# Narrow projections side by side in array halves, and the stacked v from the transposed v

### Which function is being tuned?

```
xx = shift(x) - x
xw, xa, xg, xk, xv, xr = x + xx * x_w, ...        # token mixing
w  = -softplus(-(w0 + tanh(xw @ w1) @ w2)) - 0.5  # w1 256x64, w2 64x256
a  = sigmoid(a0 + xa @ a1 @ a2)                   # a1 256x64, a2 64x256
g  = sigmoid(xg @ g1) @ g2                        # g1 256x128, g2 128x256
v  = xv @ W_v                                     # 256x256
# then a recurrence over the tokens with state S (64x64 per head)
```

### What does the change do?

- w1 moves from behind g1 into the next slot, and runs with a1: their matmuls alternate, w1 in column half 0 of the array, a1 in column half 1 (its output lands on partitions 64 to 127). The wait for xw alone is gone, the one for xa covers both.
- tw and ta become the lower and upper half of one tile, and w2 and a2 those of another. a2 moves one slot forward and runs with w2, in turn: w2 in row half 0, a2 in row half 1, each into its own bank. Both now wait for tanh and for the copy of a1.
- vst is made from vT: 16 products of 64x64 blocks of vT with an identity, 64 moving columns each, after a wait for vT.
- apart() stands between the waits, seven times in all.

```diff
--- before.py
+++ after.py
@@ -146,7 +146,9 @@
         w_in = {n: sb(n, [128, HALVES, w]) for n, w in
                 [("W_r", C), ("W_k", C), ("W_v", C), ("W_o", C), ("w1", 64), ("a1", 64), ("g1", 128),
                  ("wq", C), ("wk", C), ("wv", C)]}
-        w_up = {n: sb(n, [k, C]) for n, k in [("w2", 64), ("a2", 64), ("g2", 128)]}
+        w_up = {"g2": sb("g2", [128, C])[:, :]}
+        low_up = sb("w2_a2", [128, C])
+        w_up["w2"], w_up["a2"] = low_up[0:64, :], low_up[64:128, :]
         NWT = len(w_in) + len(w_up)
 
         x_tok, xn_tok = sb("x_tok", [128, B, C]), sb("xn_tok", [128, B, C])
@@ -154,7 +156,8 @@
         std, rstd = sb("std", [128, B]), sb("rstd", [128, B])
         dx = sb("dx", FM)
         mixed = {n: sb("x" + n, FM) for n in "gwakrv"}
-        tg, tw, ta = sb("tg", [128, COLS]), sb("tw", [64, COLS]), sb("ta", [64, COLS])
+        tg, low = sb("tg", [128, COLS]), sb("low", [128, COLS])
+        tw, ta = low[0:64, :], low[64:128, :]
         kraw, rT, vT, gT, sg, av, kk, sq, nrm, kmod, bonus = (
             sb(n, FM) for n in ("kraw", "rT", "vT", "gT", "sg", "av", "kk", "sq", "nrm", "kmod", "bonus"))
         cs, csp = dx, mixed["g"]
@@ -235,7 +238,7 @@
             for n, tile in list(w_in.items()):
                 sp.dma_start(tile[:, :, :], io[n]).then_inc(s_w.sem, 16)
             for n, tile in list(w_up.items()):
-                sp.dma_start(tile[:, :], io[n]).then_inc(s_w.sem, 16)
+                sp.dma_start(tile, io[n]).then_inc(s_w.sem, 16)
             s_store.open(sp)
 
             def load_x(t):
@@ -333,19 +336,35 @@
                 yield 2
                 pe.wait_ge(s_mix.sem, s_mix.at(t, 1))
                 project("g1", two(w_in["g1"]), two(mixed["g"]))
-                pe.wait_ge(s_mix.sem, s_mix.at(t, 2))
-                project("w1", two(w_in["w1"]), two(mixed["w"]), 64)
                 yield 3
                 pe.wait_ge(s_mix.sem, s_mix.at(t, 3))
-                project("a1", two(w_in["a1"]), two(mixed["a"]), 64)
+                free("w1")
+                apart()
+                free("a1")
+                apart()
+                for i in range(2):
+                    w1 = mm(bank("w1", 64, COLS), w_in["w1"][:, i, :], mixed["w"][:, i, :], start=(i == 0), stop=(i == 1),
+                            tile_position=(0, 0))
+                    a1 = mm(ps[64:128, job_no["a1"] % F, 0:COLS], w_in["a1"][:, i, :], mixed["a"][:, i, :],
+                            start=(i == 0), stop=(i == 1), tile_position=(0, 64))
+                w1.then_inc(s_job.sem, s_job.up())
+                a1.then_inc(s_job.sem, s_job.up())
                 pe.wait_ge(s_mix.sem, s_mix.at(t, 4))
                 project("k", two(w_in["W_k"]), two(mixed["k"]))
                 yield 4
                 pe.wait_ge(took["A"].sem, took["A"].at(t, taken["w1"][1]))
-                project("w2", [w_up["w2"]], [tw[:, :]])
+                pe.wait_ge(took["V"].sem, took["V"].at(t, taken["a1"][1]))
+                apart()
+                free("w2")
+                apart()
+                free("a2")
+                apart()
+                for o in range(2):
+                    w2, a2 = (mm(bank(n)[:, COLS * o:COLS * o + COLS], w_up[n][:, 128 * o:128 * o + 128], low_, start=True, stop=True,
+                                 tile_position=(row, 0)) for n, low_, row in (("w2", tw, 0), ("a2", ta, 64)))
+                w2.then_inc(s_job.sem, s_job.up())
+                a2.then_inc(s_job.sem, s_job.up())
                 yield 5
-                pe.wait_ge(took["V"].sem, took["V"].at(t, taken["a1"][1]))
-                project("a2", [w_up["a2"]], [ta[:, :]])
                 pe.wait_ge(s_xsq.sem, s_xsq.at(t, 1))
                 free("ms")
                 for h in range(2):
@@ -380,13 +399,16 @@
                     yield k
 
                 free("vst")
-                w_v = w_in["W_v"][:, :, :].rearrange("p k (g j d) -> p k g j d", j=2, d=64)
+                apart()
+                pe.wait_ge(took["A"].sem, took["A"].at(t, taken["v"][1]))
+                apart()
                 for cb in range(CB):
-                    for i in range(2):
+                    for g in range(2):
                         for j in range(2):
-                            last = mm(ps[64 * j:64 * j + 64, job_no["vst"] % F, 128 * cb:128 * cb + 128],
-                                      mixed["v"][:, i, 64 * cb:64 * cb + 64], w_v[:, i, :, j, :],
-                                      start=(i == 0), stop=(i == 1))
+                            q = slice(64 * j, 64 * j + 64)
+                            at_ = 128 * cb + 64 * g
+                            last = mm(ps[q, job_no["vst"] % F, at_:at_ + 64], vT[q, g, 64 * cb:64 * cb + 64],
+                                      const("eye64")[q], start=True, stop=True)
                 last.then_inc(s_job.sem, s_job.up())
                 yield 16
                 yield 17
@@ -562,7 +584,7 @@
                 ready("g1")
                 f(tg[:, :], bank("g1", wide=COLS), ACT.Sigmoid).then_inc(took["A"].sem, took["A"].up())
                 ready("w1")
-                f(tw[:, :], bank("w1", 64, COLS), ACT.Tanh).then_inc(took["A"].sem, took["A"].up())
+                f(tw, bank("w1", 64, COLS), ACT.Tanh).then_inc(took["A"].sem, took["A"].up())
                 yield 3
                 yield 4
 
@@ -740,7 +762,7 @@
                 mix("r")
                 mix("v")
                 ready("a1")
-                ve.tensor_copy(ta[:, :], bank("a1", 64, COLS)).then_inc(took["V"].sem, took["V"].up())
+                ve.tensor_copy(ta, ps[64:128, job_no["a1"] % F, 0:COLS]).then_inc(took["V"].sem, took["V"].up())
                 ready("k")
                 ve.tensor_copy(kraw[:, :, :], halves(bank("k"))).then_inc(took["V"].sem, took["V"].up())
                 dve.wait_ge(took["V"].sem, took["V"].at(t))
```

### What does the profiler show before the change?

How to read it: one execution, slowest core, us unless ns; L and a number is a source line. 1 busy time by engine, 2 the same in 40 slices (tenths; PEclk the granted TensorE clock), 3 DMA queues, 4 the chain that set the end, 5 groups by cost and what they waited for, 6 DMA issues and landing times. The chain is left out here.

```text
span 2781.9 us, 67593 instructions
## 1 busy us (share of the span) xinstructions
PE 2546.8 (92%) x26848; PEld 1811.2 (65%) x26848; DVE 1944.4 (70%) x3760; ACT 1281.9 (46%) x1945; POOL 78.0 (3%) x94
## 2 busy tenths in 40 slices
PE   6999999998999896799999999999959999999999
PEld 4777777777777775233333333333249999999998
DVE  6777777777777773798888888888445555656554
ACT  3333333333333330256666666666734454454544
POOL 0000000000000000110000000000050000000000
PEclk9999999999999997799999999999979999999999
DMA  2000000000000000311101102110030001010100
GB/s 73 14 25 24 21 21 21 21 21 21 23 24 23 24 20 16 88 35 47 54 13 58 38 25 58 30 37 10 11 117 28 27 30 32 24 36 21 38 19 27
DMA packets 138289, 90.26 MB, mean 32 GB/s; under 512 B 68544, under 2 KB 130624, under 8 KB 138048
## 3 DMA queue, kind: packets, MB, share of 16 engines
q1 hardware_dynamic: 136448, 81.34, 10.3%
q0 software_dynamic: 1600, 5.24, 0.6%
HBM read 56.89 MB, written 29.36 MB: 31 GB/s over the span
## 5 line engine op out<-in xcount | busy, mean ns | idle before, releaser
L1246 DVE TENSOR_REDUCE a_mx<-a_pm 128x1 f32<-128x512 f32 (+3 forms) x1120 | 709.2, 672 | 144.7 <-PE a_pm L1144 83.1
L1228 ACT ACTIVATE a_pt<-a_sc 128x1024 f32<-128x1024 f32 (+3 forms) x640 | 544.9, 897 | 360.2 <-PE a_sc L1168 188.1
L1144 PE MATMUL a_pm<-a_ka,a_qa 96*128 96x512 bf16 (+3 forms) x1280 | 401.9, 354 | 15.9 <-DMA a_qa<-q_scratch 11.7
L1165 PE MATMUL a_sc<-a_qa,a_ka 98*128 98x512 bf16 (+3 forms) x1280 | 354.2, 349 | 29.0 <-ACT a_pt L1228 18.5
L1144 PEld LDWEIGHTS a_pm<-a_ka,a_qa 96*128 96x128 bf16 x1280 | 123.3, 97 | 307.1 <-DVE a_mx L1246 214.1
L1184 PE MATMUL a_po<-a_pt,a_v_st 128*32 128x512 f32 (+3 forms) x2560 | 300.9, 542 | 0.1
L1771 DVE TENSOR_TENSOR e_h_lo<-v_all,e_h_hi 128x512 fp32r<-128x512 f32 x208 | 145.9, 702 | 189.4 <-ACT e_h_hi L1618 188.2
L1165 PEld LDWEIGHTS a_sc<-a_qa,a_ka 98*128 98x128 bf16 x1280 | 116.7, 98 | 147.0 <-ACT a_pt L1228 58.8
L1616 ACT ACTIVATE v_all<-e_ps 128x512 f32<-128x512 f32 x176 | 103.5, 588 | 124.1 <-PE e_ps L1508 123.4
L1508 PE MATMUL e_ps<-e_h_hi,e_e_l_hi 128*128 128x256 f32 x512 | 147.7, 288 | 0.0
L1508 PE MATMUL e_ps<-e_h_lo,e_e_l_hi 128*128 128x256 f32 x512 | 144.8, 283 | 0.0
(11 more groups left out here) (314 smaller groups left out, 5512.0 us busy)
## 6 DMA issues: line engine op xcount, KB each, us to landing
a_ka<-k_scratch SPq DMA_DIRECT2D x192, 64.0 KB, 2.3
a_qa<-q_scratch SPq DMA_DIRECT2D x192, 64.0 KB, 2.3
o_scratch<-a_o_sb SPq DMA_DIRECT2D x32, 256.0 KB, 2.6
v_all<-o_scratch SPq DMA_DIRECT2D x256, 32.0 KB
q_scratch<-r_q_part SPq DMA_DIRECT2D x192, 32.0 KB, 1.8
k_scratch<-r_k_part SPq DMA_DIRECT2D x192, 32.0 KB, 1.5
r_x_tok<-in_x SPq DMA_DIRECT2D x32, 128.0 KB, 2.1
s_scratch<-r_s_tok SPq DMA_DIRECT2D x32, 128.0 KB, 1.7
```

Of the source, the lines that this page charges most:

```text
L1144: last = mm(out[:, at_:at_ + width], qa[b][0:NP, qc, h0 + i, 128 * (qt % 4):128 * (qt % 4) + 128], ka[b][0:NP, h0 + i, 512 * kc:512 * kc + ...
L1165: last = mm(sc[x][:, y, off:512], ka[b][:, h, 128 * j:128 * j + 128], qa[b][:, qc, h, off:512], start=True, stop=not diag)
L1228: nc.scalar.activation(pt[x][g % 2][:, :, off:512], sc[x][:, :, off:512], ACT.Exp).then_inc(s_p[x], 1)
L1246: ve.tensor_reduce(mx[:, h0:h0 + heads, qt, kc:kc + 1].rearrange("p h o -> p (h o)"), pm[:, k % RING, 0:heads * width].rearrange("p (h w) ...
```

### How fast was the old version?

| | |
|---|---|
| median of 3 runs | 2785.02 us (2784.21 to 2785.96) |
| the profiled execution | 2783.87 us, span of its instructions 2781.9 us |
| TensorE busy | 2546.8 us, 92% of the span |
| VectorE busy | 1944.4 us, 70% |
| ScalarE busy | 1281.9 us, 46% |
| mean granted TensorE clock | 0.976 |

### What did the forecast say?

TensorE was taken as the bound for most of a turn. Savings of 0.88 - 0.34 + 0.98 + 0.89 - 0.36 = 2.05 us over 15 turns, plus 0.9 ahead of the loop and 2.4 from the clock, gave 2751 us, range 2738 to 2768.

### Faster or slower?

The edit saved 1.3% of the run time.

The changed kernel takes 2749.91 us (median; 2745.84 to 2751.43), the kernel before 2784.61 beside it: a ratio of 0.987, 95% interval 0.9848 to 0.9892. The forecast was 2751. The total is right, but it came out of errors that cancel, which is luck, and the profile shows them.

The account below looks back on a forecast made before the run.

Parts of the forecast that it names:

- parts 1 and 3: w1 beside a1, w2 beside a2: n matmuls last n + 1 record lengths, 1.12 us a pair; saving 0.88 and 0.98.
- the forecast pause: Behind g1, with w1 moved away, TensorE waits for zz before the next two products: 0.34 us of new idle time.
- part 4: vst as 32 records of 64x64 takes 1.01 us instead of 1.90, saving 0.89; its wait for vT costs nothing.
- part 5: Semaphore increments between the waits: three places with a wait at 0.12 us each, costing 0.36 us a turn.
- The loop branch: At the turn's end TensorE stands idle 1.82 us in its loop branch before the mean; taken as unchanged.
- The clock: In turns with half clock at g1, the products replace w1 and swallow the 0.34 us idle: 2.4 us back in all.
- The front ahead of the loop: The front before the loop has no back to overlap; saving taken as 0.9 us, between nothing and 2.05.
- signs of being wrong: Pairs taking 2 us, TensorE's idle time growing over 0.4 us a turn, or g1 slow in nearly all turns.
- serial row halves: Rival: w2 and a2 in row halves don't overlap, 16 us less saved, 2767 us; chance 0.09.
- exposed weight loads: Rival: same-row weight loads aren't hidden, w1 with a1 costs 3.08 us, total 2782, no visible change; chance 0.03.
- Half clock in every turn: Rival: an added TensorE pause ahead of w1 brings half clock to 8 more turns, 13 us, 2764; chance 0.08.
- The slower case: Rival: in both kinds of half each record waits for its own weight load, 30 us lost, 2815; chance 0.03.

Follow-up runs that it names:

- the two filled kernels: Kernels before and after, each with unused matmuls on constants in both pauses ahead of g1 and ahead of the loop branch: 2772.47 and 2726.11 us.
- the runs with partial filling: Kernel after with unused matmuls only in the pauses ahead of g1 (2796.23 us), also with twelve increments (2765.39), or only ahead of the loop branch (2772.74).
- the two pauses filled: Kernel after with unused matmuls on constants in TensorE's two pauses ahead of g1, behind the transposes and ahead of the wait for xg: 2796.23 us.

### Why was the prediction right?

The mechanism was right: TensorE's work behind g1 sets the turn, the halves overlap, VectorE and ScalarE were not late. The sizes were not.

- **Pairs** (parts 1 and 3): forecast 1.12 each, measured 1.01 and 1.09. The count of n + 1 record lengths was wrong in its picture: the records of one half don't hold up the other half (not alternating them changed nothing). The new place then costs the forecast pause (0.35 measured, 0.34 forecast).
- **vst** (part 4): 0.93 instead of 1.01.
- **Semaphores** (part 5): the term of 0.36 was a misreading. The 0.59 in front of the old vst is not the price of its wait: with two more increments it is 0.47. What went was, by all signs, a change of tile shape, though no run changes the shape alone. The same appears at W_o and ms, each 0.10 shorter with no 64-row group between them, which the prediction left out. The Trainium skill, "TensorEngine Tiling (Array Packing)", Key Properties, says that a change of tiling mode drains the engine; these rows fit that and would put it at 0.10 to 0.12 us.
- Together the three stretches save 0.65 + 1.17 + 1.12 = 2.94 us a turn, where the sum had 2.05. The runs with one part each, and the two filled kernels (2.92), show it.
- **The loop branch** ("I take that as unchanged"): the step that failed. From g2 to the next g1 a turn lost 18.19 - 17.55 = 0.64 us, 0.36 of it ahead of the mean and 0.28 behind it. The runs with the new vst lost 0.17 to 0.90 here, w1 with a1 and w2 with a2 alone 0.04.
- **The clock**: forecast 2.4 us back. Instead, the mean stretch from g1 to k is 5.30 where 4.43 is full clock, 0.87 lost; before, 5.70 and 5.08, 0.62 lost: 0.25 a turn more. The forecast let the slow stretch last as long as before, with the products in w1's place. In four of the six slow turns it went on through both products into the pair, about 6 us instead of 3.7, and 2.4 to 2.6 us were lost in each.
- 2.94 - 0.64 - 0.25 = 2.05 a turn. Two errors of 0.9 cancelled, and that is luck: the second execution of the same kernel gained 2.29 a turn.
- The front ahead of the loop gave 0.91 (first g1 in the loop at 61.71 instead of 62.62), as taken, and 0.92 between the two filled kernels, but 0.17 in the second execution.
- The whole span is 33.0 us shorter: 0.9 ahead of the loop, 28.4 in fourteen turns, 7.7 from the last g1 to the last W_o, less 4.0 in the later phases, which the change doesn't touch. They took 1681.5 us before, 1685.5 after and 1682.9 to 1689.6 in the other traces. Beyond one turn's saving the last two terms mostly cancel as well.

One of the prediction's own signs of being wrong did show: TensorE's idle time in a turn grew by 0.67 us on average (6.08 to 6.75), more than the 0.4 that it allowed. The two turns compared at the head of this text differ by only 0.28. Two slips of the prediction don't move its forecast: the window of the earlier trace rows ends before w1 does, so that the 8 records of g1 and w1 take 3.70 us up to the products and not 3.35, and half way from 2751 to 2729 is 2740, not 2738.

Of the rivals, serial row halves and exposed weight loads are out: w2 and a2 last 1.09 together, and w1 and a1, which share their rows, 1.01. The rule of the Trainium skill that part 1 names ("TensorE: Matmul & The Clock Gate", Part 3) does not hold for them. Half clock in every turn did not come. The slower case did not come from its mechanism, but the runs with partial filling show how near one is: with the two pauses filled, the stalls cost more than the whole change gains.

Open: that instructions are loaded late is read from the times of the blocks in the traces, and no run changes the loading by itself. Why the earlier block begins so shortly before the branch in some turns and not in others, and why the stall is gone at 2001 and 2005 instructions, is not known.

### What carries over to other kernels?

Two narrow float32 matmuls in different halves of the array cost as much as one, in column halves and in row halves, and in either order, so look for pairs and for neighbours of one tile shape. Judge a part by its own stretch at full clock, and then look at what the clock and the loop branch do with the time won: here they took 0.9 of 2.9 us a turn in the execution traced first. Where TensorE waits in a pause that is followed by half clock, work on constants in the pause can pay (2749.9 to 2726.1 us with all pauses filled), but only with a look at the start of the loop and at the instruction queue, since the same filling in two places alone, with 18 instructions more in a turn, made the kernel slower than before.

### What was not expected of the hardware?

A matmul can start ahead of an earlier one in the program if it lies in another half: a1's first record started 0.01 us behind w1's first, with w1's second matmul ahead of it in the program. A semaphore increment on TensorE's stream was hidden for the first two in a row and cost 0.1 us for each of three more. Four matmuls and two increments more in a turn raised the stall behind the branch from 0.7 to 2.4 us, and twelve further increments took it away. Each stall ended 1.2 to 1.6 us behind the landing of a block of instructions.
